# Causal attention with two score passes: holding scores back, and the order and number of small DMAs

## What was changed

While an item's scores are being made, the plan now lets the next score step go only if the share of scores done stays near the share of the next item's passes made (`in_pace`). With all of the next item's passes made, or with no next item, there is no such condition. The two float16 rows of maxima of one parity are now neighbours in `mparts`, so that one DMA places both: two DMAs an item in place of four. On SyncE, the placement of maxima (and the store) of a unit comes ahead of the loads of queries and of the rest planned at the same unit. In the plan's durations, `split` goes from 1900 to 1500 ns and `rows` from 3000 to 4000 ns.

```diff
--- before.py
+++ after.py
@@ -51,7 +51,7 @@
 PROBS = 4
 Q_SLOTS = 8
 Q_LOAD = DMA * 6
-Q_USE = Q_LOAD + DMA * 4
+Q_USE = Q_LOAD + DMA * 2
 SCORE_BANKS = 3
 UNIT_SLOTS = 2
 REST_SLOTS = 2
@@ -77,7 +77,8 @@
     weigh_start = 130
     exp_start, exp_column, exp_least = 100, 0.85, 220
     max_start, max_column = 115, 1.04
-    split, rows = 1900, 3000
+    split, rows = 1500, 4000
+    lead, ahead = 6500, 2000
     take, invert, put = 710, 250, 710
     select, normalise = 650, 620
     add, project = 420, 1000
@@ -130,10 +131,26 @@
         def read_time(u):
             return W.add if u[0] is None else W.max_start + W.max_column * columns(u)
 
+        def in_pace(h):
+
+
+            n = steps[h // 2][0]
+            if n + 1 == N_ITEMS or to_make[n + 1] == 0:
+                return True
+            whole = sum(exp_time(s) for s in range(START[n], START[n + 1])) * J
+            done = sum(exp_time(s) for s in range(START[n], h // 2)) * J + (h % 2) * exp_time(h // 2) * 2
+            made_part = 1 - to_make[n + 1] / columns_of[n + 1]
+            return done <= made_part * max(whole - W.lead, 0) + W.ahead
+
         def at(times, index):
             if index < 0:
                 return 0.0
             return times[index] + W.notice if index < len(times) else NEVER
+
+        columns_of = {m: 0 for m in range(N_ITEMS)}
+        for u in passes:
+            columns_of[u[0]] += columns(u)
+        to_make = dict(columns_of)
 
         while True:
             now = free["pe"]
@@ -149,7 +166,7 @@
                 u = projections[0][1]
                 unit_at = max(now, projections[0][0], at(read, len(made) - UNIT_SLOTS), rested.get(u[1], NEVER))
             score_at = NEVER
-            if pair < 2 * N_STEPS:
+            if pair < 2 * N_STEPS and in_pace(pair):
                 score_at = max(now, at(exped, 2 * pair + 1 - SCORE_BANKS), rows.get(steps[pair // 2][0], NEVER))
             weigh_at, piece, whole = NEVER, 0.0, 0
             if step < N_STEPS and step < pair // 2:
@@ -224,6 +241,7 @@
                     length = W.project
                 else:
                     passes.popleft()
+                    to_make[u[0]] -= columns(u)
                     length = max(W.row + W.score_column * columns(u) / 2, 60) + (W.mask if u[1] is None else 0)
                 free["pe"] = begin + length
                 made.append(begin + length + W.score_latency)
@@ -849,26 +867,24 @@
             def place_maxima(m):
                 sp.wait_ge(m_ready, m + 1)
                 for par in range(2):
-                    for part in range(2):
-                        row = par * HALF + SK + part
-                        base = (part * 2 + par) * 8
-                        sp.dma_start(q_st[row:row + 1, m % Q_SLOTS, :, :].rearrange("p r (t n) -> p (r t) n", t=NT),
-                                     mrows[base:base + 8, m % 2, :]).then_inc(q_in[m % Q_SLOTS], DMA)
+                    row = par * HALF + SK
+                    sp.dma_start(q_st[row:row + 2, m % Q_SLOTS, :, :].rearrange("p r (t n) -> p (r t) n", t=NT),
+                                 mrows[par * 16:par * 16 + 16, m % 2, :]).then_inc(q_in[m % Q_SLOTS], DMA)
 
             for c in range(2):
                 sp.wait_ge(kept.rest_out[c], DMA * NCH // 2)
             for p in range(N_PAIRS // 2, N_PAIRS // 2 + REST_SLOTS):
                 load_rest(p)
             for k, u in enumerate(UNITS):
+                if u[0] is None:
+                    store(k, u[1], u[2])
+                elif PLAN.last_unit[u[0]] == k:
+                    place_maxima(u[0])
                 for m in PLAN.queries_at.get(k, ()):
                     sp.wait_ge(s2_ready, START[m - Q_SLOTS + 1] * J)
                     load_q(sp, kept, parts_d, m)
                 for p in PLAN.rest_at.get(k, ()):
                     load_rest(p)
-                if u[0] is None:
-                    store(k, u[1], u[2])
-                elif PLAN.last_unit[u[0]] == k:
-                    place_maxima(u[0])
             for n in range(2):
                 sp.wait_ge(out_done[n], N_PAIRS // 4 * NT * DMA)
 
@@ -1022,9 +1038,11 @@
                 wait(dve, m_ready, m)
                 link(v.tensor_reduce(out=negmax[:, :], in_=maxes[:, 0:qc + 1, :].rearrange("p k c -> p c k"),
                                      axis=AX.X, op=ALU.max, negate=True))
-                link(v.tensor_scalar(mparts[:, 0:16], negmax[:, :], 1.0 / HI, None, ALU.mult))
-                link(v.scalar_tensor_tensor(mparts[:, 16:32], mparts[:, 0:16], -HI, negmax[:, :],
-                                            op0=ALU.mult, op1=ALU.add))
+                high, low = (mparts[:, :].rearrange("p (par part c) -> p par part c", par=2, part=2)[:, :, i, :]
+                             for i in range(2))
+                whole = negmax[:, :].rearrange("p (par c) -> p par c", par=2)
+                link(v.tensor_scalar(high, whole, 1.0 / HI, None, ALU.mult))
+                link(v.scalar_tensor_tensor(low, high, -HI, whole, op0=ALU.mult, op1=ALU.add))
                 assert done[0] == SPLIT_STEPS
                 if m >= 2:
                     dve.wait_ge(q_in[(m - 2) % Q_SLOTS], ((m - 2) // Q_SLOTS + 1) * Q_USE)
```

## What the kernel has to compute

```python
xn = _layernorm(x, axis=-1)
x = x + _L0_attn_ref(xn, ...) + _L0_ffn_ref(xn, ...)
...
scores = jnp.einsum('bhqd,bhkd->bhqk', q, k) * scale
causal = jnp.tril(jnp.ones((Tx, Tx), dtype=bool))
scores = jnp.where(causal, scores, jnp.float32(-jnp.inf))
weights = jax.nn.softmax(scores, axis=-1)
out = jnp.einsum('bhqk,bhkd->bhqd', weights, v)
...
return out @ w_out
```

## Baseline

| what | value |
|---|---|
| median of 3 runs | 1724.43 us |
| the profiled execution's own time | 1721.04 us |
| its span | 1719.3 us |
| TensorE busy | 1562.3 us (91%) |
| VectorE busy | 1399.6 us (81%) |
| ScalarE busy | 1220.3 us (71%) |
| GpSimd busy | 102.0 us (6%) |
| chain that ended last: PE, DVE, ACT | 58%, 21%, 4% |
| ScalarE's idle time ahead of exponentials, most of it ended by the scores' matmuls (L911) | 357.9 us, 320.9 us of it |

### Its profile

How to read it: one execution, slowest core, us unless ns; L and a number is a source line. 1 busy time by engine, 2 the same in 40 slices (tenths; PEclk the granted TensorE clock), 3 DMA queues, 4 the chain that set the end, 5 groups by cost and what they waited for, 6 DMA issues and landing times.

```text
span 1719.3 us, 35975 instructions
## 1 busy us (share of the span) xinstructions
PE 1562.3 (91%) x14514; PEld 542.4 (32%) x14514; DVE 1399.6 (81%) x1733; ACT 1220.3 (71%) x2448; POOL 102.0 (6%) x165
## 2 busy tenths in 40 slices
PE   5999878888889889899898989899999999999997
PEld 3556322222222223222232323232332323232333
DVE  6433678788889979898997989799899798988773
ACT  4430345656578679588686979699898898888775
POOL 0000111000000000000000000000000000000102
PEclk9999777989899889899898999899999999999999
DMA  4996100000000000000000000000000100000001
GB/s 130 193 212 161 57 10 6 6 6 6 6 6 1 6 6 2 6 6 1 6 1 6 2 6 2 6 2 6 26 7 6 31 2 19 19 18 14 26 14 39
DMA packets 50863, 46.65 MB, mean 27 GB/s; under 512 B 8454, under 2 KB 50312, under 8 KB 50696
## 3 DMA queue, kind: packets, MB, share of 16 engines
q1 hardware_dynamic: 49466, 43.22, 9.8%
q10 hardware_dynamic: 1234, 1.13, 0.2%
HBM read 27.28 MB, written 16.78 MB: 26 GB/s over the span
## 4 chain that ended last, share of the span: by engine, by line
PE 58%; DVE 21%; ACT 4%; SPq 3%; issue 2%; DMA 1%; POOL 0%; POOLq 0%; ACTq 0%
PE acc L928 26%; DVE maxes L1002 20%; PE s L911 14%; PE s L888 14%; ACT probs L967 4%; PE s L892 2%; PE s L901 2%; SPq L855 1%; SPq L342 1%; DMA q_st<-mrows 1%; DVE o_t L1038 0%; DVE mrows L1032 0%; POOL probs L985 0%; DVE negmax L1023 0%; DVE mparts L1025 0%
## 5 line engine op out<-in xcount | busy, mean ns | idle before, releaser
L967 ACT ACTIVATE probs<-s 128x512 f32<-128x512 f32 (+3 forms) x2304 | 1164.3, 559 | 357.9 <-PE s L911 320.9
L1002 DVE TENSOR_REDUCE maxes<-s 128x2 f32<-128x1024 f32 (+3 forms) x1152 | 1222.9, 1126 | 142.1 <-PE s L888 84.6
L928 PE MATMUL acc<-probs,v_sb 128*17 128x256 f32 (+2 forms) x8704 | 682.9, 399 | 0.7 <-POOL probs L985 0.4
L911 PE MATMUL s<-q_st,k_st 50*128 50x512 f16 (+3 forms) x2304 | 446.8, 380 | 80.5 <-ACT probs L967 37.8
L888 PE MATMUL s<-k_st,q_st 48*128 48x512 f16 (+3 forms) x2304 | 452.7, 387 | 46.2 <-DVE maxes L1002 40.6
L888 PEld LDWEIGHTS s<-k_st,q_st 48*128 48x128 f16 x2304 | 130.9, 94 | 441.2 <-issue 434.7
L928 PEld LDWEIGHTS acc<-probs,v_sb 128*17 128x17 f32 x8704 | 162.0, 98 | 276.1 <-issue 238.4
L911 PEld LDWEIGHTS s<-q_st,k_st 50*128 50x128 f16 x2304 | 112.1, 94 | 306.3 <-ACT probs L967 179.0
L985 POOL TENSOR_SCALAR_AFFINE_SELECT probs<-probs 128x512 f32<-128x512 f32 x128 | 81.2, 635 | 1418.2 <-ACT probs L967 1418.2
L892 PE MATMUL s<-mask,ident_b 128*128 128x128 bf16 x512 | 76.0, 232 | 0.0
L736 PE MATMUL qk_ps<-xnT,wqkv 128*128 128x512 f32 x128 | 62.4, 640 | 6.1 <-DVE stage L673 6.0
(11 more groups left out here) (80 smaller groups left out, 330.2 us busy)
## 6 DMA issues: line engine op xcount, KB each, us to landing
x_sb<-in_x SPq DMA_DIRECT2D x16, 512.0 KB, 4.6
qk_parts<-stage SPq DMA_DIRECT2D x32, 256.0 KB, 3.4
k_st<-qk_parts SPq DMA_DIRECT2D x48, 128.0 KB, 5.5
q_st<-qk_parts SPq DMA_DIRECT2D x192, 32.0 KB
rest_scratch<-x_sb SPq DMA_DIRECT2D x8, 512.0 KB, 2.9
rest<-rest_scratch SPq DMA_DIRECT2D x8, 512.0 KB, 4.0
out<-rest SPq DMA_DIRECT2D x32, 128.0 KB, 1.7
q_st<-mrows SPq DMA_DIRECT2D x128, 2.0 KB
```

Of the source, the lines that this page charges most:

```text
L911: mm(s2[:, (e + par) % SCORE_BANKS, q0:CH], k_at(SM, par, 2 * g + r, kc * CH + i * P, P), q_at(SM, par, n, r, q0, CH - q0), start=True, st ...
L928: last = mm(acc[32 * j:32 * j + VW, a:b], v_sb[:, kc * NT + i, g * J + j, :], probs[:, mu % PROBS, j, a:b], start=(pos == 0 and a == q0), ...
L967: nc.scalar.activation(probs[:, mu % PROBS, j, q0:CH], s2[:, e % SCORE_BANKS, q0:CH], ACT.Exp, scale=scale).then_inc(exp_done, 1)
L1002: v.tensor_reduce(out=dst, in_=s1[:, slot:slot + 2, 0:n], axis=AX.X, op=ALU.max).then_inc(s1_read, 1)
```

## Expected

VectorE was taken to bound the first half, with savings of 48 to 79 us by its busy share or 65 us by handoffs, and the second half unchanged; about 63 us off gave 1661 us, range 1630 to 1702.

## Timing with the edit

Run time went down by 5.4%.

The changed kernel takes 1632.66 us (median of 4 runs, 1630.33 to 1633.27), against 1724.87 us for the kernel before in the same comparison: a ratio of 0.9463, 95% interval [0.9447, 0.9479], or 92.2 us less. Its profiled execution took 1633.17 us, with a span of 1631.4 us.

A forecast was written before the change was run, and what follows sets the result against it.

The forecast's parts named there:

- the main mechanism: First half, SP queue: 2.64 us of query loads and half of 2.69 us of placements, 4.0 us together, leave TensorE's wait path.
- The wait costs more than itself: First half, 16 us after a handoff: clock 0.57, VectorE busy 8.35 us; next 17 us: clock 1.00, busy throughout.
- the better end: First half, bounded by VectorE: at 95% busy it takes 961 us, 79 us less; at 92%, 992 us, 48 us less.
- The term that was mis-sized: First half, handoffs: 13 times about 5 us of VectorE idle time gives 65 us.
- The falling half: Second half, clock 1.00 and TensorE busy 452 of 479 us: no such waits, taken as unchanged.
- The count of waits: First half: TensorE waits thirteen times for the placed maxima, 37.6 us in all.
- The hold as a cover: First-half handoffs: holding scores back keeps some 6.5 us of them in hand, so even a late placement is covered.
- The other side: First half starves ScalarE and TensorE, scores pushed into second: 104 us back against 79 gained, some 1750 us; chance of slower 0.06.

## Looking back

### Why the prediction was right, and which term it sized wrongly

The direction and the main mechanism were right. The time (1632.66 us) lay at the low end of the range of 1630 to 1702 us, inside it by 2.7 us only; the likeliest value, 1661 us, was 28 us too high.

**The main cause.** At nine handoffs of the rising half, SyncE issued six loads of queries (2.64 us, for the item seven places on; the prediction said eight) and then four small placements (2.69 us) before the maxima that TensorE waited for could land. TensorE takes its work in a fixed order, so it stood still for about 3.9 us with passes behind the blocked scores, and VectorE, which sets the pace there, ran dry. With the placement (and, in the same lines, the stores) put ahead of the loads and nothing else changed, the kernel took 1683.27 us, 42.1 us less than before; with two DMAs in place of four as well, 1663.29 us, 64.1 us less, at an unchanged order on TensorE. That is 70% of the 92.2 us of the whole change.

VectorE's idle time shows where each gain came from. The rising half, from 200 us to the 20th splitting of maxima, has 18 handoffs; "at" one means the 25 us from the start of its splitting, or up to the next. The nine are those with the loads first in the kernel before.

| kernel | its time, us | VectorE idle at the nine, us | at the other nine | elsewhere | in all |
|---|---|---|---|---|---|
| before | 1724.87 | 64.0 | 34.0 | 29.3 | 127.3 |
| before, placement first | 1683.27 | 22.7 | 37.3 | 29.9 | 89.9 |
| and two DMAs | 1663.29 | 9.2 | 32.3 | 29.4 | 70.9 |
| and the new durations | 1643.08 | 4.6 | 24.0 | 27.2 | 55.9 |
| and the hold: the whole change | 1632.66 | 4.9 | 17.4 | 24.3 | 46.6 |
| before, with the hold alone | 1690.24 | 21.4 | 51.0 | 25.1 | 97.5 |
| before, idle time filled at the nine | 1698.68 | 38.8 | 31.8 | 31.3 | 101.9 |

Putting the placement first took 41.3 us of idle time from VectorE at the nine, and the kernel gained 42.1 us.

These shares hold for the edits added in this order. The new durations also move the loads: in the plan before, nine sets of loads fall on the very unit of work whose maxima are placed, with the new durations one does, and with the hold as well none does. In the changed kernel the placement would therefore come ahead of those loads even with the old order in SyncE's code. The new durations with the old SyncE code were not run.

**The wait costs more than itself.** The prediction said so, and read it from a granted clock of 0.57 in the 16 us after a wait. The runs bear it out: TensorE's waits for the maxima summed to 37.6 us, and the shorter path on SyncE took off 64.1 us. Filling the idle time at those nine handoffs with matmuls without use, with the first score still 8.2 to 8.3 us after the splitting began, took off 26.6 us (19 to 33 us by the interval) by the clock alone. Waits and clock together come to about 64 us, as much as the shorter path took off; that they meet this closely is chance, given the interval and a clock that in neither kernel came back to 1.00. The trace shows the level: 0.50, which is 1.2 GHz, in the two slices of 5 us from 635 us on, after TensorE had idled 3.84 us, and 1.00, 2.4 GHz, at the same handoff after the change. The Trainium skill, page "TensorE: Matmul & The Clock Gate", section "What's actually happening", says that the default state is throttled and that activity lifts it; the trace agrees, and activity without use counted too: behind the filler the clock read 1.00 from 625 to 630 us.

**VectorE bounds the rising half.** The prediction offered 95% busy, 961 us for the half, as the better end. The half measured 953.28 us with VectorE busy for 906.69, which is 95.1% (the half is cut 3.4 us earlier here; at that cut, 95% would have been 957 us). This end was right; the likeliest value was taken from a point below it.

**The term that was mis-sized** is that of the handoffs, 13 times 5 us or 65 us, from which about 63 us were taken for the whole. It met the 64.1 us that the shorter path gave, but by luck: the gain came from nine handoffs, not thirteen, and each gave more than 5 us. In the whole change VectorE's idle time fell by 59.1 us at the nine, 6.6 us each. The term left out what the plan gives: its two new durations took off 20.2 us (1663.29 to 1643.08 us, no wait for the maxima in either kernel), the hold on the scores 8 to 10 us more (to 1632.66 us). Much of that is VectorE's idle time at the other nine handoffs, 34.0 us before and 17.4 us after, most of which had no wait for the maxima.

**The falling half** was taken as unchanged. It became 4.6 us shorter (482.70 to 478.12 us), and 4.2 us of that came with the two durations.

**The count of waits.** The prediction spoke of thirteen, as the sum in the profile does. Nine of them, at 3.79 to 4.05 us, carry nearly all; the loads of queries stood first at just those nine. Together they are 35.0 of the 37.6 us. At the others the loads had been issued earlier or came later, and the wait was 1.34, 0.65 or 0.31 us or none.

**The hold as a cover.** The prediction expected the hold to cover even a late placement by keeping 6.5 us of scores in hand. With the hold alone, the waits for the maxima stayed at 34.7 us and the kernel took 1690.24 us: 37 us less than before, but not by covering the wait. At one handoff TensorE idled 4.53 us with the loads of queries still first. The 6.5 us are a number of the plan; in that run TensorE's work lasted about 4.4 us (from 550.21 us, the start of the splitting, to the start of the wait at 554.6), no longer than without the hold (4.3 to 4.5 us at the nine handoffs).

**The other side**, a starving of ScalarE and a push of scores into the full second half, did not come: ScalarE's idle time ahead of its exponentials fell from 357.9 to 268.0 us, and the second half did not grow.

**What stays open.** Why the two durations are worth 20 us without a wait for the maxima in either kernel was not taken apart. The traces show VectorE's idle time in the rising half going from 70.9 to 55.9 us, 12.9 of these 15.0 us at the handoffs, and the clock from 0.93 to 0.95; which of the two durations and which moves in the order do it, no run isolates. Nor was it isolated how the hold alone gained 37 us with the waits nearly as long. Its trace has five long waits in place of nine (4.5 to 5.5 us each), VectorE idle for 97.5 us in place of 127.3, and a clock of 0.93 in the rising half, where the kernel before had 0.89.

### What to carry to other kernels

When an engine with a fixed order waits for a small DMA, follow the wait back to the issuing queue and look at what was issued just before it: transfers that are wanted much later belong behind it, and each DMA saved ahead of the landing is worth its issue time. Price such a wait by more than its idle time: look at the granted clock and at the bounding engine in the stretch behind it. Where a build-time plan orders the work, its durations are tuning knobs of their own, and a lead counted in the plan's time has to be checked in the trace.

### What the runs showed of the hardware that was not expected

Useless work made the kernel faster: 252 added matmuls (nine times 28) in idle time that was there anyhow took off 26.6 us, by the clock. With the same fillers at eight further handoffs without a real wait, and without the one of item 17, only 8.4 us were left of this gain; the eight fillers are 38 us long together.

Issuing a DMA that moves 2 KB took SyncE's queue 0.64 us, as did the 4 KB one (1.27 us for two), while one load of queries of 32 KB took 0.44 us to issue (2.64 us for six). In these rows the time on the issuing queue did not go by the bytes. Whether it goes by the shape of the transfer or by where the data lies (the small ones go within SBUF, the loads come from DRAM), no run here separates.
